# Feature-major edge attributes and 1 MB zero fills in a two-layer graph network

**Trace summary.** The page is one execution under the profiler, slowest core; times in us unless marked ns, Lnnn a source line. Parts: engine busy times, 40 slices in busy tenths (PEclk is TensorE's granted clock), DMA queues, the critical chain, the costliest instruction groups (busy, mean ns, idle before and its releaser), DMA issues. The chain is left out here.

```text
span 1316.5 us, 26379 instructions
## 1 busy us (share of the span) xinstructions
PE 1081.6 (82%) x5888; PEld 788.1 (60%) x5888; DVE 1081.2 (82%) x3658; ACT 917.1 (70%) x2055; POOL 818.0 (62%) x792
## 2 busy tenths in 40 slices
PE   1787899999999999999999188877777777777762
PEld 0555688888888888888888145544444444444442
DVE  3888488998989898898989379999888878887882
ACT  0555478898988889898889455676646665666582
POOL 0677777777777741221212664777777777777776
PEclk9888899999999999999999598999989998999885
DMA  7999567767777776665655321112111212222111
GB/s 264 342 328 330 179 180 219 223 213 230 221 230 230 229 216 184 196 190 186 197 184 176 110 51 43 36 45 46 50 52 51 56 53 55 55 56 56 49 41 36
DMA packets 145073, 193.89 MB, mean 147 GB/s; under 512 B 36459, under 2 KB 70744, under 8 KB 145018
## 3 DMA queue, kind: packets, MB, share of 16 engines
q1 hardware_dynamic: 105998, 123.63, 30.7%
q0 software_dynamic: 25088, 43.70, 12.0%
q10 hardware_dynamic: 13932, 26.02, 5.6%
HBM read 97.82 MB, written 102.96 MB: 153 GB/s over the span
## 5 line engine op out<-in xcount | busy, mean ns | idle before, releaser
L417 POOL DMA_INDIRECT rows<-table_scratch,gather_i x196 | 197.2, 1006 | 250.2 <-SPq L386 192.6
L417 POOL DMA_INDIRECT attr_sb<-table_scratch,src_idx x196 | 209.3, 1068 | 78.7 <-issue 74.7
L410 POOL DMA_INDIRECT out<-an,out_idx x196 | 216.3, 1104 | 64.7 <-issue 61.3
L410 POOL DMA_INDIRECT table_scratch<-rows,scatter_i x196 | 194.4, 992 | 97.1 <-issue 50.6
L1024 PE MATMUL bank<-w_sb,hT 128*128 128x128 f32 x1568 | 201.1, 281 | 0.0
L1024 PEld LDWEIGHTS bank<-w_sb,hT 128*128 128x128 f32 x1568 | 182.4, 191 | 22.2 <-issue 22.2
L550 ACT ACTIVATE o<-o,nb,rs 128x128 f32<-128x128 f32 x392 | 160.8, 487 | 0.0
L601 ACT ACTIVATE xT<-bank 128x512 f32<-128x512 f32 x49 | 29.3, 597 | 164.5 <-PE bank L1046 164.5
L565 ACT ACTIVATE hT<-bank,b_sb 128x512 f32<-128x512 f32 x196 | 122.4, 676 | 5.4 <-PE bank L1013 5.4
L557 ACT ACTIVATE x<-x,nb,rs 128x128 f32<-128x128 f32 x294 | 123.0, 486 | 2.6 <-DVE nb L779 2.6
L534 ACT ACTIVATE x_hi<-bank 128x512 fp32r<-128x512 f32 x98 | 58.6, 598 | 69.0 <-PE bank L999 69.0
(11 more groups left out here) (157 smaller groups left out, 2868.2 us busy)
## 6 DMA issues: line engine op xcount, KB each, us to landing
table_scratch<-zeros ACTq DMA_DIRECT2D x49, 512.0 KB, 6.8
an<-table_scratch SPq DMA_DIRECT2D x98, 256.0 KB
xn<-x SPq DMA_DIRECT2D x98, 256.0 KB
table_scratch<-x SPq DMA_DIRECT2D x98, 256.0 KB
out<-o SPq DMA_DIRECT2D x98, 256.0 KB
attr_sb<-attr SPq DMA_DIRECT2D x48, 256.0 KB
reset_sb<-reset_scratch SPq DMA_DIRECT2D x49, 128.0 KB, 3.0
table_scratch<-rows,scatter_i POOLq DMA_INDIRECT x196
```

Of the source, the lines that this page charges most:

```text
L410: pool.indirect_dma_start(out=target, out_offset=bass.IndirectOffsetOnAxis(ap=index[:, j:j + 1], axis=0), in_=source(j), in_offset=None, b ...
L417: pool.indirect_dma_start(out=target(j), out_offset=None, in_=source, in_offset=bass.IndirectOffsetOnAxis(ap=index[:, j:j + 1], axis=0), b ...
```

**Timings so far.**

- median of 3 runs: 1322.15 us
- lowest to highest: 1320.78 to 1326.81 us
- span of the profiled execution: 1316.5 us
- TensorE busy: 1081.6 us (82%)
- VectorE busy: 1081.2 us (82%)
- ScalarE busy: 917.1 us (70%)
- GpSimd busy: 818.0 us (62%)
- HBM read, written: 97.82 MB, 102.96 MB

**Reference program.**

```python
# layer 0
sums = segment_sum(edge_attr, dst, num_segments=50000)
counts = segment_sum(ones, dst, num_segments=50000)
agg = sums / maximum(counts, 1.0)[:, None]
h = relu(concatenate([x, agg], -1) @ W1 + b1)
x = layernorm(x + h @ W2 + b2)
# layer 1
q, k, v = split(x @ qkv_w.T + qkv_b, 3, axis=1)
scores = (q[tgt] * k[src]).reshape(-1, 8, 16).sum(-1) * 16 ** -0.5
w = segment_softmax(scores, tgt)
msg = (v[src].reshape(-1, 8, 16) * w[:, :, None]).reshape(-1, 128)
x = layernorm(x + segment_sum(msg, tgt) @ out_w.T + out_b)
```

**Change tried.** The host now pads the attributes to 49 x 512 edges and hands them over transposed within each group (`attrT`, 49 x 128 x 512), so that a group arrives feature-major. The scan reads the attributes from SBUF and the marks from PSUM, where the matmul left them; the forward transposes, the bf16 copy and the special case of the last, shorter group are gone. All four scaled evictions of a group are on ScalarE, VectorE has the scan alone. The table is filled in 25 steps of 2048 rows (1 MB; 8 KB contiguous in each partition, the last one smaller), in three regions that are waited for as a whole: 10 fills ahead of the loop, one before each of five stretches of 8 groups, and the other 10 after group 39's evictions. A scatter waits for the regions that reach below its last target; a node group among the first waits for its own regions, from node group 16 on for all three. The source of the zeros is the buffer `mx`, whose first element VectorE sets to its start value after the node stage, once the fills are done. Splitting the biases moves from VectorE to GpSimd, copying `rcount` to ScalarE, and the first four loads of the attention loop move behind the start of the node stage.

```diff
-ZROWS = -(-NODES // (EG * P))
+ZROWS = 16
 ZSTEP = P * ZROWS
-ZFILLS = 3
-ZFIRST = EG - 1 - EG // 4 * ZFILLS
+ZNUM = -(-NODES // ZSTEP)
+ZREGIONS = (0, 2, 10, ZNUM)
+ZLOOP = 5
+ZTAIL = 16
...
-        zeros = sb("zeros", [P, 4 * P])
+        zeros = mx[:, :, :].rearrange("p a e -> p (a e)")[:, 0:ZROWS * P]
...
+        def region_zeroed(r):
+            return 16 * (ZREGIONS[r + 1] - ZREGIONS[r]) + (1 if r else 0)
+        def last_fill(rows):
+            return min(-(-rows // ZSTEP), ZNUM)
...
# sync engine
             def attr_load(g, k):
-                wait(sp, s["a_T"], g - 3)
+                wait(sp, s["a_scan"], g - 3)
                 stand(sp, "gate_sp")
-                sp.dma_start(attr_sb[:, k, :, :],
-                             attr[bass.ds(g * GROUP, GROUP), :].rearrange("(j p) f -> p j f", p=P))\
+                sp.dma_start(attr_sb[:, k, :], attrT[bass.ds(g, 1), :, :].rearrange("g p e -> (g p) e"))\
                     .then_inc(attr_in[k], 16)
...
             def mean_load(g, k):
...
-                sp.wait_ge(s["zeroed"], node_zeros(g, k))
-                if isinstance(g, int) and g == 3:
-                    sp.wait_ge(s["a_scan"], EG)
+                if isinstance(g, int):
+                    for r in range(len(zero_out)):
+                        if last_fill(node_base(g) + GROUP) > ZREGIONS[r]:
+                            sp.wait_ge(zero_out[r], region_zeroed(r))
+                else:
+                    for r in range(len(zero_out)):
+                        sp.wait_ge(zero_out[r], region_zeroed(r))
...
             def node_io(g, k, _=None):
+                if isinstance(g, int) and g == 12:
+                    for q in range(4):
+                        layer1_loads(q, q)
...
# GpSimd
                 if g < EG:
                     pool.wait_ge(s["a_mean"], g + 1)
-                    pool.wait_ge(s["a_mean_act"], g + 1)
-                    pool.wait_ge(s["zeroed"], pool.value_load(need_zeroed[:, g:g + 1], min_val=1, max_val=EG))
+                    pool.wait_ge(zero_out[0], region_zeroed(0))
+                    fills = [pool.value_load(need_zeroed[r - 1][:, g:g + 1], min_val=1, max_val=region_zeroed(r))
+                             for r in (1, 2)]
+                    pool.wait_ge(zero_out[1], fills[0])
+                    stand(pool, "gate")
+                    pool.wait_ge(zero_out[2], fills[1])
                     stand(pool, "gate")
                     scatter(table_d, scatter_i[:, g * TILES:(g + 1) * TILES], lambda j: rows[:, g, j, :], mean_out[k])
...
# ScalarE
-            act.wait_ge(s["rows_in"], 32)
-            def zero_fill(z, done):
-                base = min(z * ZSTEP, NODES - ZSTEP) if isinstance(z, int) else z * ZSTEP
-                act.dma_start(table_d[bass.ds(base, ZSTEP), :].rearrange("(p a b) f -> p a (b f)", p=P, b=4),
-                              zeros[:, :].unsqueeze(1).to_broadcast((P, ZROWS // 4, 4 * P))).then_inc(done, 16)
-            for z in range(3):
-                zero_fill(z, s["zero_first"])
-            act.wait_ge(s["rcount_in"], 16)
-            for z in (*range(3, ZFIRST), EG - 1):
-                zero_fill(z, s["zero_first"])
-            act.wait_ge(s["setup_c"], 7)
+            def zero_fill(z):
+                region = sum(z >= first for first in ZREGIONS[1:])
+                base = z * ZSTEP
+                if base + ZSTEP <= NODES:
+                    act.dma_start(table_d[base:base + ZSTEP, :].rearrange("(p r) f -> p (r f)", p=P), zeros)\
+                        .then_inc(zero_out[region], 16)
+                else:
...
+            for z in range(ZREGIONS[2]):
+                zero_fill(z)
+            act.wait_ge(s["setup_t"], 5)
+            for b in range(2):
+                nc.scalar.activation(rcount_t[:, b * (ET // 2):(b + 1) * (ET // 2)],
+                                     banks[6][:, b * P:b * P + ET // 2], ACT.Copy).then_inc(s["rcount_set"], 1)
             def mean_act(g, k, q):
...
-                if inside(g, EG):
-                    act.wait_ge(s["a_T"], g + 1)
-                    wait(act, s["a_scan"], g - 1)
-                    nc.scalar.activation(same_sb[:, k % 2, :], banks[4 + k % 2][:, :], ACT.Copy)\
-                        .then_inc(s["a_same"], 1)
                 h, m = g - 1, (k - 1) % 4
                 if inside(h, EG):
                     act.wait_ge(s["a_back"], h + 1)
-                    for j in range(TILES // 2, TILES):
+                    for j in range(TILES):
...
+            for part in range(ZLOOP):
+                zero_fill(ZREGIONS[2] + part)
+                for g in range(part * 8 + 1, part * 8 + 9):
+                    mean_act(g, g % 4, g // 4)
+            for z in range(ZREGIONS[2] + ZLOOP, ZNUM):
+                zero_fill(z)
+            for g in range(ZLOOP * 8 + 1, EG + 1):
+                mean_act(g, g % 4, g // 4)
...
# VectorE
             def sums(g, k, _=None):
-                if inside(g, EG):
-                    dve.wait_ge(s["a_same"], g + 1)
...
-                    V.tensor_tensor_scan(sumT[:, k, :], same_sb[:, k % 2, :], banks[k % 2][:, :], start,
-                                         ALU.mult, ALU.add).then_inc(s["a_scan"], 1)
-                h, m = g - 1, (k - 1) % 4
-                if inside(h, EG):
-                    dve.wait_ge(s["a_back"], h + 1)
-                    for j in range(TILES // 2):
-                        i = V.tensor_scalar(rows[:, bass.ds(h, 1), j, :].rearrange("p g f -> p (g f)"),
-                                            banks[2 + m % 2][:, j * P:(j + 1) * P],
-                                            rcount_t[:, bass.ds(h * TILES + j, 1)], None, ALU.mult)
-                    i.then_inc(s["a_mean"], 1)
+                dve.wait_ge(s["a_same"], g + 1)
+                dve.wait_ge(attr_in[k], slot_count(g, k, 16))
+                wait(dve, s["a_back"], g - 3)
+                wait(dve, s["a_scan"], g)
+                start = 0.0 if isinstance(g, int) and g == 0 else sumT[:, (k - 1) % 4, GROUP - 1:GROUP]
+                V.tensor_tensor_scan(sumT[:, k, :], banks[4 + k % 2][:, :], attr_sb[:, k, :], start,
+                                     ALU.mult, ALU.add).then_inc(s["a_scan"], 1)
...
# TensorE
                 if inside(g, EG):
-                    last = isinstance(g, int) and g == EG - 1
-                    if not last:
-                        pe.wait_ge(attr_in[k], slot_count(g, k, 16))
                     wait(pe, s["a_scan"], g - 1)
-                    for j in range(TILES):
-                        src = attr_tail[:, j, :] if last else attr_sb[:, k, j, :]
-                        T.transpose(banks[k % 2][:, j * P:(j + 1) * P], src, ident[:, :])
                     pe.wait_ge(same_in[k], slot_count(g, k, 16))
                     T.matmul(banks[4 + k % 2][:, :], ones3[0:1, :], same_row[:, k, :], start=True, stop=True)\
-                        .then_inc(s["a_T"], 1)
+                        .then_inc(s["a_same"], 1)
...
-                    for j in range(TILES):
-                        i = T.transpose(banks[2 + 4 * (j // 2) + m % 2][:, j * P:(j + 1) * P], sumT[:, m, j * P:(j + 1) * P],
+                    for j in range(TILES):
+                        i = T.transpose(banks[2 + m % 2][:, j * P:(j + 1) * P], sumT[:, m, j * P:(j + 1) * P],
                                         ident[:, :])
```

More of the change, by code:

```diff
@@ L51, with build @@
 LATE = 1
-def build(nc, x, attr, dst_tile, next_tile, src_tile, dst_row, prev_row, first_dst, last_dst, w1, b1, w2, b2, qkv_wT, qkv_b, out_wT,
+def build(nc, x, attrT, dst_tile, next_tile, src_tile, dst_row, prev_row, first_dst, last_dst, w1, b1, w2, b2, qkv_wT, qkv_b, out_wT,
           out_b, ident_c, head_sum_c, out):
@@ L97, in build @@
         start_in = sb("start_in", [P, 1])
-        needs = sb("needs", [P, 3])
-        needs_i = sb("needs_i", [1, 3 * P], I32)
+        needs = sb("needs", [P, 4])
+        needs_i = sb("needs_i", [1, 4 * P], I32)
         need_scattered = needs_i[:, 0:NG]
         need_stored = needs_i[:, P:P + EG]
-        need_zeroed = needs_i[:, 2 * P:2 * P + EG]
+        need_zeroed = [needs_i[:, c * P:c * P + EG] for c in (2, 3)]
         w1_hi, w1_lo = sb("w1_hi", [P, 2, HID], F32R), sb("w1_lo", [P, 2, HID], F32R)
@@ L109, in build @@
                                       for n in ("x_hi", "x_lo", "a_hi", "a_lo"))
-        attr_sb = sb("attr_sb", [P, 4, TILES, P])
+        attr_sb = sb("attr_sb", [P, 4, GROUP])
         sumT = sb("sumT", [P, 4, GROUP])
         rows = sb("rows", [P, EG, TILES, P])
-        attr_tail = sb("attr_tail", [P, TILES, P])
         reset_sb = sb("reset_sb", [P, 4, GROUP], BF16)
@@ L154, in build @@
         base_i, base_f, base_c = lend(o2, 4, NG, I32, EG), lend(o2, 5, NG, parts=EG), lend(o2, 6, NG, parts=EG)
-        zbase_i, zbase_f, zbase_c = lend(o2, 7, EG, I32, EG), lend(o2, 8, EG, parts=EG), lend(o2, 9, EG, parts=EG)
         same_bf = sb("same_bf", [P, EROW], BF16)
@@ L158, in build @@
```

(119 more changed lines are left out.)

**After the run.** Run time stayed within half a per cent, up by 0.31%.

The changed kernel takes 1326.73 us (median of 11 runs, 1320.27 to 1329.21) where the kernel before takes 1322.16 us (11 runs). The ratio is 1.0031, 95% interval 1.0016 to 1.0047. The profiled execution has a span of 1327.4 us, against 1316.5 us; 6 of these 11 us lie in the attention loop, whose length in the profiled executions varies from 573 to 579 us over the kernels of this study, so the medians count.

The account below looks back on a forecast made before the run. The edge loop was taken as bound by its pace (24 + 71 = 95 us) and by DMA traffic (100 us); the first node group at 100 instead of 145.7 us saves 45, less 8 for late fills, net 37: 1285 us, range 1266 to 1304.

Parts of the forecast that it names:

- The late fills, charged with 8 us: Behind the edge loop: ten fills (10.5 MB) drain beside the node loads and the scatters, at a cost of 8 us.
- The prediction's way to the other side: Late fills delay loads and scatters; the node stage idles about 50 us, time ends at 1330 us; slower given 0.03.
- The loop's end, put at 100 us: Edge loop: 95 us by scan start and pace, 100 us by traffic; first node group near 100 us, saving 45 us.
- The first node group before the change, taken as 145.7 us: Kernel before, TensorE: first node group read as about 145.7 us, the start from which the 45 us saving was counted.
- The first scan, put at 24 us: Start of the edge loop: larger fills block ScalarE less, so the first scan moves from 33.25 to 24 us.
- The pace, put at 1.45 us a group: Edge loop: scan, four back transposes and four evictions remain, 1.45 us a group against 2.25 us, 71 us in all.
- The sum of the traffic as a second bound of 100 us: Ahead of the node stage: 12.8 MB attributes, 15.7 MB fills, about 3.5 MB scatters and loads at 0.32 MB/us, 100 us.
- The node stage hands the start through: Node stage, bound by TensorE: passes the 45 us earlier start through to the end.

**Why the prediction was wrong.**

The forecast was 1285 us: the edge loop would end so much earlier that the first node group came at 100 us, 45 us sooner, and 8 us of this would go to the late fills. Measured was 1326.73 us against 1322.16 us. Two steps failed: the end of the loop, and the price of the late fills.

The main cause that nothing was gained: the ten late fills, 10 MB issued in one burst after group 39's evictions, took back what the faster loop had won. ScalarE issues them from the same stream as its evictions. Two go out at once; issuing the rest holds it for 10.7 us in which nothing is evicted, VectorE's scans stand 9.9 us, and the DMA engines are full (394 GB/s) when the last groups' masks and the first node loads are wanted. The first node group came at 141.2 us, as late as before (140.2 us). With only these ten fills moved, one ahead of each of the first ten node groups, it came at 123.6 us and the kernel took 1308.05 us, a ratio to the kernel before of 0.9893 where the change as made has 1.0031: the burst is worth some 18 us. With the whole burst moved behind the loop's last eviction, the loop ended at 119.8 us, but ScalarE was held 10.5 us ahead of the first node group, group 4 waited another 6.8 us for a load, and the time was 1323.89 us. So the loss goes with the burst, not with the place.

But the burst is not the larger part of what the forecast missed. Without it the first node group still came at 123.6 us and not at 100 us, and 1308.05 us is still above the forecast's range (1266 to 1304 us). By the traces, of the 42 us between forecast and measurement 23.6 lie in the loop itself, 9.6 in the late fills beyond the 8 charged, 5.5 in the row that was taken for the first node group before, and 3.6 in the node stage; these are differences of starts in one execution each.

Step by step:

- **The late fills, charged with 8 us: a step that failed, and the one that took the gain.** The prediction took them for traffic that drains behind the loop beside the node loads. In the code they stand ahead of the evictions of the last nine groups, in ScalarE's own stream, and issuing them held the engine. The term is 17.6 us at the first node group, not 8, and for 9.9 us of this VectorE stands while ScalarE does nothing but issue. This could have been read beforehand: in the kernel before, 13 fills of 512 KB took 27.36 us to issue, a line that the prediction used only for the start of the loop. The prediction's way to the other side, in which the late fills give all back and the time ends at 1330 us, came near the time by luck in part: it had the node stage idle, and here it is the edge loop that stops.
- **The loop's end, put at 100 us: the step with the larger miss.** It is 123.6 us even without the burst. Three terms below make it: the first scan, the pace, and the traffic as the bound.
- **The first node group before the change, taken as 145.7 us.** That row was the second group's; the first was at 140.2 us. The possible gain was 5.5 us smaller from the outset.
- **The first scan, put at 24 us.** It came at 31.3 us (33.3 us before). The ScalarE queue was indeed held for less (ten fills in 7.2 us), but TensorE, which spreads the first mask, stood 13.4 us for the counts, which go through DRAM, while the DMA engines were 91% busy in the first 30 us, mostly with the 10 MB of early fills. Group 4 then waited 6.5 us for its mask row. Together 14 us. That the early fills are what held both up was not tested.
- **The pace, put at 1.45 us a group.** It was 1.65 us (2.13 us before). The scan kept its 1.28 us, but TensorE ran the whole loop at the lower of its levels: four back transposes took 1.11 us and the mask's matmul 0.60 us, in place of the 0.65 and 0.38 us that many groups of the loop before had. One after the other, with little overlap, they make the 1.58 us that an undisturbed group takes. The prediction saw the clock and took the mean of the old loop.
- **The sum of the traffic as a second bound of 100 us.** The bytes were about right, but they were not what bound here: with the ten fills moved into the node stage 34 MB (274 GB/s over 123.6 us) had been moved when the first node group came, and the DMA engines were 81% busy. Where the fills from the third region on were spread evenly over the loop they were 95% busy (45 to 106 us); then the first node group came at 129.7 us, 6 us later than with the ten fills in the node stage, and the time was 1316.07 us (ratio 0.9956).
- **The node stage hands the start through.** True of its steady part: both kernels keep 5.91 us a group. But a block of eight issues for the attention loop, put ahead of node group 12's loads, made TensorE wait 2.5 us and the group 2.7 us late; issued a pair at a time, the wait was gone. Before that the start was 1.1 us late, and 1.3 us more went ahead of group 2, where TensorE's 512-column matmuls took 0.63 us each until about 151 us (0.39 us from 147.6 us on in the kernel before). Together 5.1 us at group 12, of which 4.7 us are left at the start of the attention loop, about as much as the medians differ (4.6 us).

Still open: what the loop would gain with TensorE at its higher level, which was not tried; how the loss of the burst divides between the held ScalarE and the traffic; and the worth of the block of issues in the whole time, where the run without it gave a ratio of 1.0021 and an interval that overlaps that of the change as made.

**What to carry to other kernels.**

A large transfer issued from an engine that also computes costs that engine its issue time, and this can be much longer when several stand in a row (here 0.34 us for a fill by itself, 1.4 us each for seven in a row): look in the profile how long issues took there, and spread them one per step, in a stage that has room. Ask of each load that shares the DMA engines with a burst who waits for it. And before a gain is counted from a stage that ends earlier, find the exact first row of the next stage and read what that waits for.

**What the runs showed of the hardware.**

**Issues in a row hold the engine that issues.** A 1 MB fill issued by itself took ScalarE 0.34 us. Of ten in a row (nine of 1 MB and a smaller one) the first two took 0.34 and 0.45 us, then seven took 9.57 us and 9.31 us in two kernels; at 394 GB/s the DMA engines move some 3.8 MB in 9.57 us (an estimate from these two figures), about half of the seven. That the queue had no room for more is the likely reading; the trace shows the durations alone. The Trainium skill, page DMA: Bandwidth & Descriptors, section "Issuing engines are not separate DMA queues", says that DMAs from the scalar, sync and gpsimd engines run on the same 16 DMA engines and interleave. The trace agrees: TensorE waited 2.90 us for a 1 KB mask row on the sync engine's queue while ScalarE's fills ran. The same section calls the time to initiate a DMA usually small beside the DMA itself; here one issue took up to 1.4 us beside a median of 15.1 us from issue to landing, but the issues in a row add up to 10.7 us of ScalarE.

**With fewer transposes, the rest of TensorE's loop ran slower.** With the forward transposes gone, every group of the loop shows 1.11 us for four transposes, up to node group 1; the 512-column matmuls of the node stage go from 0.63 to 0.39 us only at about 151 us. In the loop before, with twice the transposes, the same work took 0.65 us in many groups, from 38.6 us on (granted clock 0.81 between 45 and 100 us). Four further kernels without the forward transposes, each the changed kernel with one edit, show 1.11 us throughout their loops as well. That the missing transposes are the cause is likely, but no run puts them back. The granted-clock column reads 1.00 for the loop after, which the durations contradict: they, not the column, show the level there, the lower of the two. The Trainium skill, page TensorE: Matmul & The Clock Gate, section "What's actually happening", gives 1.2 GHz for the idle state and 2.4 GHz for the busy one. The two durations of the same matmul agree with two levels; but the lower one stood here while the profile has TensorE busy 57.3 of 61 us, and no run shows why.
